# Latent attention: keys' masked copies on VectorE, the next batch's input a turn earlier, the keys' projection in two parts

### What does this kernel compute?

```python
kv_d, q_d = x @ kv_d_w, x @ q_d_w              # x: rmsnorm of the input, latents of 64
k_p = (kv_d @ k_u_w).reshape(b, s, NH, RD)
q_p = (q_d @ q_u_w).reshape(b, s, NH, RD)
v = (kv_d @ v_u_w).reshape(b, s, NH, HD)
k_r = apply_rope((x @ rope_k_w).reshape(b, s, NH, RD), cos, sin)
q_r = apply_rope((q_d @ rope_q_w).reshape(b, s, NH, RD), cos, sin)
k, q = concat([k_p, k_r]), concat([q_p, q_r])
scores = where(causal, einsum('bqhd,bkhd->bhqk', q, k) / 4, min)
out = einsum('bhqk,bkhd->bqhd', softmax(scores), v).reshape(b, s, H) @ o_w
```

### What does the change do?

The keys' masked copies are made by VectorE, right after the rotation, and no longer by ScalarE. In turns in which `now` or `after` is a latent batch, TensorE transposes the outputs of `before`, and VectorE divides them, ahead of the maxima of `now`. The keys' projection has two parts, with the maxima's transposes between them. For latent batches but the first, the input is transposed and copied at the end of the turn before (as `far`). ScalarE copies the values in the turn in which they are projected, and scales the input of `far` ahead of the exponentials. GpSimd takes the power for `far` ahead of the router's low part, and VectorE prepares it ahead of the rotation. One wait of TensorE on GpSimd's masking is dropped.

```diff
--- before.py
+++ after.py
@@ -248,6 +248,17 @@
         def at(buf, i):
             return buf[:, i, :] if isinstance(i, int) else buf[:, bass.ds(i, 1), :]
 
+        def early_t(far):
+
+            return far if far and far[0] is MLA0 and far[1] > 0 else None
+
+        def late_t(after):
+
+            return after if after and not early_t(after) else None
+
+        def latent_order(now, after):
+            return MLA0 in [t_[0] for t_ in (now, after) if t_]
+
         def router(old):
 
             if old and old[0] is MLA0:
@@ -505,10 +516,10 @@
                     masked(*now, 1)
                 if after and after[0] is XATTN0:
                     plus_bias(*after)
+                if far and far[0] is MLA0:
+                    a0(*far)
                 if router(old):
                     low(*router(old))
-                if far and far[0] is MLA0:
-                    a0(*far)
                 if before:
                     d2(*before)
 
@@ -580,10 +591,6 @@
                     if i == 0:
                         act.wait_ge(s_lam, 4)
                         act.activation(lam[:, 2:4], lam[:, 0:2], ACT.Exp).then_inc(s_lame, 1)
-                if ph is MLA0:
-                    wait(act, ph, "k_sb", i, 1)
-                    wait(act, ph, "st_ps", i - 1)
-                    head_pairs_and_one(i, raw[:, :, :])
                 if ph is XATTN0:
                     wait(act, ph, "k_ps", i, 1)
                     wait(act, ph, "st_ps", i - 1)
@@ -755,9 +762,9 @@
                     maps(now, before, after, far)
                     return
                 nxt, ahead = after[0] if after else None, far and far[0] is MLA0
-                if now:
+                if now and now[0] is not MLA0:
                     values(*now)
-                if after:
+                if late_t(after):
                     x_t(*after)
                 if before:
                     outputs(*before)
@@ -767,18 +774,22 @@
                     context_features(*after)
                 if ahead:
                     square(*far)
-                if after:
+                if after and nxt is not MLA0:
                     k_pairs(*after)
                 if nxt is XATTN0:
                     token_features(*after)
+                if nxt is MLA0:
+                    values(*after)
+                if ahead:
+                    scaled(*far)
                 if now:
                     weigh(*now, 0)
                     weigh(*now, 1)
                 if router(old):
                     router_xt(*router(old))
                     high(*router(old))
-                if ahead:
-                    scaled(*far)
+                if early_t(far):
+                    x_t(*far)
 
             def pair_tokens(ph, ps, sb_, banks, g, h):
 
@@ -889,6 +900,15 @@
                 wait(dve, ph, "st_ps", i - 1)
                 dve.tensor_tensor(raw[:, :, :], rope1[:, 0:KC, :], rope1[:, KC:2 * KC, :], ALU.add).then_inc(sems["k_sb"], 1)
                 dve.tensor_tensor(stat[:, i % 2, :, :], rope2[:, 0:KC, :], rope2[:, KC:2 * KC, :], ALU.add).then_inc(sems["q_sb"], 1)
+
+            def k_pairs(ph, i):
+
+                wait(dve, ph, "k_sb", i, 1)
+                wait(dve, ph, "st_ps", i - 1)
+                for r_ in range(2):
+                    ins = dve.tensor_scalar(mv[:, i % 2, :, r_, :], raw[:, :, :], CONST[:, C_MASK + r_:C_MASK + r_ + 1],
+                                            CONST[:, C_ONE + r_:C_ONE + r_ + 1], ALU.mult, ALU.add)
+                ins.then_inc(sems["mv_sb"], 1)
 
             def bits(ph, i):
 
@@ -1214,14 +1234,17 @@
                     logits(*router(older))
                 if old and "x_out" in old[0].fires:
                     x_out(*old)
+                if before and latent_order(now, after):
+                    divided(*before)
                 if now:
                     maxima_t(*now)
-                if before:
+                if far and far[0] is MLA0:
+                    a0(*far)
+                if before and not latent_order(now, after):
                     divided(*before)
                 if after and after[0] is MLA0:
                     rope(*after)
-                if far and far[0] is MLA0:
-                    a0(*far)
+                    k_pairs(*after)
                 if before and before[0] is not XATTN0:
                     o_t(*before)
                 if after and after[0] is ATTN0:
@@ -1404,16 +1427,16 @@
                         ins = mm(t1[:, c_, :], up[HI, 1, c_ * P:c_ * P + P], latT[HI, :])
                     ins.then_inc(sems["q_ps"], 1)
 
-            def keys(ph, i):
+            def keys(ph, i, part):
 
                 if ph is not MLA0:
                     return
                 free0(ph, i)
-                for part, w in enumerate((wv("wm_kx"), wv("wm_kr"))):
-                    for c_ in range(KC):
-                        for k in range(KC):
-                            mm(t0[:, KC * part + c_, :], w[:, k, c_ * P:c_ * P + P], xT[:, k, :],
-                               start=(part == c_ == k == 0), stop=False, skip_group_check=True)
+                w = wv("wm_kr" if part else "wm_kx")
+                for c_ in range(KC):
+                    for k in range(KC):
+                        mm(t0[:, KC * part + c_, :], w[:, k, c_ * P:c_ * P + P], xT[:, k, :],
+                           start=(part == c_ == k == 0), stop=False, skip_group_check=True)
 
             def f3(ph, i):
 
@@ -1468,7 +1491,6 @@
                 wait(pe, ph, "mv_sb", i, 1)
                 wait(pe, ph, "q_sb" if ph is MLA0 else "qk_a", i, 1)
                 wait(pe, ph, "exp", i)
-                wait(pe, ph, "sub", i)
                 if ph is MLA0 and i == 0:
                     pe.wait_ge(s_init, 2)
                 if ph is ATTN1:
@@ -1695,16 +1717,20 @@
                     scores_of(*now)
                 if before and router(older):
                     logits(*router(older))
-                if after:
+                if late_t(after):
                     a0(*after)
                 if before:
                     weighted(*before)
                 if after:
                     f1(*after)
-                    keys(*after)
+                    keys(*after, 0)
+                if before and latent_order(now, after):
+                    outputs(*before)
                 if now:
                     maxima_t(*now)
-                if before:
+                if after:
+                    keys(*after, 1)
+                if before and not latent_order(now, after):
                     outputs(*before)
                 if after:
                     f2(*after)
```

### What did one profiled run look like?

How to read it: one execution, slowest core, us unless ns; L and a number is a source line. 1 busy time by engine, 2 the same in 40 slices (tenths; PEclk the granted TensorE clock), 3 DMA queues, 4 the chain that set the end, 5 groups by cost and what they waited for, 6 DMA issues and landing times.

```text
span 782.1 us, 15872 instructions
## 1 busy us (share of the span) xinstructions
PE 698.7 (89%) x5756; PEld 564.2 (72%) x5756; DVE 517.4 (66%) x1066; ACT 327.9 (42%) x619; POOL 65.4 (8%) x110
## 2 busy tenths in 40 slices
PE   6999999978888878997699777699999999999995
PEld 4777778856675647885366455588888888888884
DVE  2566576645555647778476466577777777777776
ACT  2444556653545334342476533233333433333331
POOL 0000111110111220001133210000000000000001
PEclk9999999999999999999899998899999999999998
DMA  8500000000000003321000000434334334334421
GB/s 293 180 2 2 2 2 2 2 1 2 1 2 2 1 2 110 126 75 41 1 1 2 1 0 14 122 114 122 94 108 121 100 95 127 107 94 117 118 74 54
DMA packets 19791, 47.56 MB, mean 61 GB/s; under 512 B 3029, under 2 KB 7253, under 8 KB 19742
## 3 DMA queue, kind: packets, MB, share of 16 engines
q1 hardware_dynamic: 19742, 46.89, 20.0%
HBM read 45.53 MB, written 1.35 MB: 60 GB/s over the span
## 4 chain that ended last, share of the span: by engine, by line
PE 53%; DVE 7%; ACT 3%; issue 2%; POOL 0%; DVEq 0%; ACTq 0%; POOLq 0%
PE S L1316 17%; PE T L1316 17%; PE OB L1316 10%; PE M L1316 8%; DVE X L1172 1%; PE OB L1528 1%; DVE bst L1179 1%; PE OB L1537 1%; DVE O L1056 1%; ACT PR L786 0%; PE T L1463 0%; ACT PT L643 0%; DVE PT L1151 0%; DVE hidl L1160 0%; ACT OT L665 0%
## 5 line engine op out<-in xcount | busy, mean ns | idle before, releaser
L1316 PE MATMUL S<-blkl,hidh 128*128 128x256 f32 x328 | 93.8, 286 | 10.8 <-DVE hidl L1160 10.8
L717 ACT ACTIVATE hidh<-PT 128x512 fp32r<-128x512 f32 x82 | 51.9, 633 | 119.9 <-DVE PT L1155 119.9
L1316 PE MATMUL S<-blkh,hidh 128*128 128x256 f32 x328 | 93.3, 284 | 0.0
L1316 PE MATMUL S<-blkh,hidl 128*128 128x256 f32 x328 | 93.2, 284 | 0.0
L723 ACT ACTIVATE SM<-T 128x512 f32<-128x512 f32 x82 | 49.0, 598 | 100.1 <-PE T L1316 100.1
L1316 PEld LDWEIGHTS S<-blkl,hidh 128*128 128x128 f32 x328 | 62.9, 192 | 15.4 <-ACT hidh L717 12.0
L1022 DVE TENSOR_REDUCE mxp<-S 128x8 f32<-128x1024 f32 x48 | 56.6, 1221 | 21.1 <-PE S L1316 21.0
L1144 DVE SCALAR_TENSOR_TENSOR SM<-M,PR 128x512 f32<-128x512 f32 x40 | 27.7, 692 | 60.6 <-PE T L1316 49.5
L1316 PEld LDWEIGHTS S<-blkh,hidh 128*128 128x128 f32 x328 | 63.3, 193 | 3.4
L1316 PE MATMUL T<-HTl,blkh 128*128 128x512 f32 x164 | 65.6, 400 | 0.0
L1316 PE MATMUL T<-HTh,blkh 128*128 128x512 f32 x164 | 65.6, 400 | 0.0
(11 more groups left out here) (255 smaller groups left out, 1455.9 us busy)
## 6 DMA issues: line engine op xcount, KB each, us to landing
PR<-route_w SPq DMA_DIRECT2D x66, 256.0 KB, 3.8
blk<-in_blocks SPq DMA_DIRECT2D x41, 384.0 KB, 4.1
PR<-route_w SPq DMA_DIRECT2D x7, 512.0 KB, 4.0
CTXT<-in_ctxT SPq DMA_DIRECT2D x1, 1024.0 KB, 9.0
CTX<-in_ctx SPq DMA_DIRECT2D x1, 1024.0 KB, 11.8
out<-X SPq DMA_DIRECT2D x4, 256.0 KB, 2.2
X<-in_x SPq DMA_DIRECT2D x1, 768.0 KB, 6.9
w_qk<-in_w_qk SPq DMA_DIRECT2D x2, 256.0 KB, 3.7
```

Of the source, the lines that this page charges most:

```text
L717: act.activation(hidh[half][:, :], hidm[half][:, :], ACT.Copy).then_inc(s_hh, 1)
L1316: return pe.matmul(out_, lhsT, rhs, start=start, stop=stop, **kw)
```

### What were the times without the change?

| | |
|---|---|
| Time, median of 3 (range) | 784.34 us (783.64 to 784.51) |
| Profiled execution: its time, its span | 783.8 us, 782.1 us |
| Busy share: TensorE, VectorE, ScalarE, GpSimd | 89%, 66%, 42%, 8% |
| Granted TensorE clock, mean of the span | 0.974 |
| From the first batch's rotated keys (`raw`, 167.9 us) to the eighth's (263.5 us) | 95.6 us |
| In the stretch 168 to 264 us: TensorE, VectorE, ScalarE busy | 80.99, 54.93, 42.16 us of 96.00 |

### What was expected?

It took the latent layer as bound by a ring of hand-overs, no engine full: 9.4 us over seven turns plus 1.6 us in the first make 11 us, less half a microsecond for longer hand-overs, giving 773.8 us (770.5 to 779.0).

### What happened to the run time?

| | before | changed |
|---|---|---|
| Time, median of four runs each (range) | 783.99 us (780.37 to 784.51) | 773.17 us (768.45 to 776.15) |
| Profiled execution: its time, its span | 783.8, 782.1 us | 776.15, 774.4 us |

The account below looks back on a forecast made before the run.

Parts of the forecast that it names:

- a ring of hand-overs: Latent layer: no engine is full; a turn, from one pair of exponentials to the next, is hand-overs taking 13.72 us.
- 1.35 us in each of the seven turns: Latent turns with a batch behind them: second scores 0.9 us earlier plus 0.47 us of exponentials' wait; 9.4 us over seven.
- 1.6 us in the turn in which the first latent batch is projected: That turn has no causal mask; the exponentials' wait from 167.68 to 169.34 goes, counted as another 1.6 us.
- 0.47 was forecast: Each latent turn: exponentials no longer wait for ScalarE's masked copies, from the second scores' end at 250.73 to 251.20.
- half of the keys' projection behind the maxima: Latent turns on TensorE: with the transposed input made a turn earlier, this brings the maxima's transposes about 1.3 us earlier.
- the maxima's transposes set the pace: Latent turns: transposes about 1.3 us earlier, partly taken back by the division on VectorE, bring second scores about 0.9 us earlier.
- the wait one step late, at the latent projection: Maxima done at 244.24 are transposed only at 246.54, because the latent projection waits for the batch's transposed input.
- The forecast's case against itself: Copies cost VectorE 1.09 us, delay output projection and next scores; each turn about 0.5 us longer, 788 us; slower 0.03.
- nothing is given back later: Stages after the latent layer depend on it in full, so none of the 11 us gain is lost there.

### Why was the prediction right, and where a step of it failed?

The forecast was 773.8 us (770.5 to 779.0), and 773.17 us was measured. The sum held, in part by luck: several of its terms were off, and their errors cancelled.

**Right: the latent turns are a ring of hand-overs, and the gain comes from there.** A turn lasts from one batch's exponentials on ScalarE to the next batch's. The forecast counted 1.35 us in each of the seven turns that have a next batch to project, and 1.6 us in the turn in which the first latent batch is projected. Measured were 1.45 us in each of the four turns from the third to the seventh latent batch, the steady ones (13.72 to 12.27), and 1.70 us in the turn of the first. From the exponentials of the last but one cross-attention batch to those of the last latent batch it is 106.88 us where it was 117.98: 11.1 us less, and the medians differ by 10.8 us.

**The main cause: TensorE no longer waits for the next batch's input, and the exponentials no longer wait for the keys' masked copies.** A steady turn has three pieces. From the exponentials to TensorE's next first scores it took 2.06 us before and 2.09 us after; from the first scores to the second 10.02 and 8.94 us; from the second scores to the exponentials 1.64 and 1.24 us. That is 1.08 us less in the second piece, which is the input's, and 0.40 us less in the third, which is the copies'. The timeline of the kernel before, the first scores and the input's transposes:

```profile
239.54 1.02 PE L1316 MATMUL S<-negb,identb 128*128 128x512 bf16 x4 [1.17 <-ACT PT L643]
...
242.85 0.41 PE L1339 MATMUL M<-CONST,xcur 128*128 128x128 f32 x2 [0.67 <-ACT xcur L544]
```

and of the changed kernel:

```profile
229.20 0.38 PE L1362 MATMUL M<-CONST,xcur 128*128 128x128 f32 x2
...
229.92 1.02 PE L1339 MATMUL S<-negb,identb 128*128 128x512 bf16 x4 [0.34 <-ACT PT L650]
```

Before, TensorE idled 0.67 us for the scaled input between the two sets of scores. The power on GpSimd stood behind the router's low part, and the scaling on ScalarE behind the exponentials. Now the transposes stand ahead of the first scores, in time in which TensorE waits for the exponentials anyway. With the input's preparation put back as before on TensorE, ScalarE and GpSimd, and all else changed, a steady turn took 13.35 us and the kernel 778.17 us: 1.08 of the 1.45 us, and 5.0 of the 10.8. With only the transposes and their copy put back it was 12.54 us; so 0.27 us were the transposes' place, and the rest the wait in front of them, with the values' copy, which was not tried by itself.

The other wait is the exponentials' for the copies on ScalarE. With the copies moved and the input and the order as before, a steady turn took 13.35 us, 0.37 less than before (0.47 was forecast), and the kernel 778.49 us against 783.29. The input alone gave 12.68 us a turn and 780.76 us. In the profiled stretch the input alone took off 5.2 us, the copies alone 6.0 us, and both without the new order 11.5 us: the input is the larger part of a steady turn, but over the stretch the two weigh about the same, because the copies alone took 1.59 and 2.17 us off the two turns around the first latent batch.

**Wrong: half of the keys' projection behind the maxima, and so the maxima's transposes, were counted as a cause.** In the forecast the maxima's transposes set the pace: they were put 1.3 us earlier, by the input and by splitting the projection together, and that was to be worth 0.9 us. They did come 1.51 us earlier after the exponentials (9.06 to 7.55), and the second scores 1.05 us earlier (12.08 to 11.03), but not by the split. With the projection whole ahead of the transposes again, and the division of the batch before's outputs behind the scaled maxima on VectorE, the transposes came 0.45 us later than in the changed kernel, yet the second scores stood at 11.03 us in both, a steady turn took 12.27 us, the same, and the kernel 772.13 us. In the changed kernel TensorE is busy for all of the 8.94 us between its two sets of scores, so what counts there is its work and the waits, not the order. The forecast also placed the wait one step late, at the latent projection: this started at 244.20 us, right behind the matmuls with the values, when the transposed input had been there since 243.92; the wait was for the scaled input, ahead of the input's transposes. The order has a use in a steady turn only while the copies are on ScalarE, where the rotated keys then come earlier: with the input changed and the copies on ScalarE the turn was 12.31 us in the new order and 12.68 us in the old one.

**Wrong: the same gain was counted in seven turns.** In the kernel before, TensorE waits for the scaled input in the four steady turns only, 2.7 us in all. The turn to the third latent batch had no such wait and gained 0.73 us, half of the 1.35.

**Right: VectorE has room for the copies.** The forecast's case against itself was that they cost VectorE the 1.09 us that they cost ScalarE, delay the output's projection and with it the next scores, and make each turn 0.5 us longer. A pair takes 0.73 us on VectorE and ends at 240.11 us, when the exponentials begin (240.10). The output's projection does start later, 0.40 us behind the start of the exponentials where it was 0.25 us ahead of it; but TensorE still waits 0.34 us for the exponentials before the next scores, so these are not held up.

**Not foreseen: TensorE's clock gave in two turns and took in one.** In the kernel before, TensorE idles 3.82 us ahead of the first latent batch's scores, and these run slower. The timeline of the kernel before, TensorE alone:

```profile
171.50 1.45 PE L1316 MATMUL S<-negb,identb 128*128 128x512 bf16 x4 [3.82 <-ACT PT L643]
172.88 2.09 PE L1316 MATMUL S<-mv,stat 32*128 32x256 f32 x16
```

and of the changed kernel:

```profile
170.43 1.02 PE L1339 MATMUL S<-negb,identb 128*128 128x512 bf16 x4 [1.89 <-ACT PT L650]
171.38 1.15 PE L1339 MATMUL S<-mv,stat 32*128 32x256 f32 x16
```

The mean granted clock of that turn was 0.88 before and 1.00 after: at the lower of the clock's levels, 1.2 GHz, the same sixteen matmuls took 2.09 us, at 2.4 GHz 1.15 us. It was 0.87 or 0.88 in the turn to the first latent batch wherever the copies were on ScalarE, three kernels of three, with 3.12 to 3.82 us of idle time ahead of the scores, and 1.00 wherever they were on VectorE, five of five, with 1.89 or 2.26 us. The Trainium skill (TensorE: Matmul & The Clock Gate, Part 1: The HAM clock gate) says that the default is the throttled state and that activity releases it. In this turn the trace agrees: the slow matmuls stand behind the longer idle times. So this turn gained 2.53 us, not 1.35.

The next turn gained 2.37 us, and that was in part luck. Its clock was 0.88 before and 1.00 in the changed kernel's profile, but 0.87 or 0.88 in all six others, with the copies on either engine. With the order put back the same 1.78 us of idle time stood ahead of its scores as in the changed kernel, and it took 13.30 us at 0.87 where the changed kernel took 11.72: some 1.6 us of the gain are the clock's, and nothing shows that the change brings it.

The last latent turn lost 2.04 us, which the forecast counted as nothing. There is no next batch to fill TensorE there. The division ahead of the scaled maxima leaves it idle for 1.47 us, and in the profiled run the clock was low behind that, 0.87 on the mean of the turn. The timeline of the changed kernel:

```profile
261.16 1.87 PE L1339 MATMUL S<-negbT,identb 128*128 128x512 bf16 x4 [1.47 <-DVE moved L1051]
262.82 0.63 PE L1559 MATMUL OB<-CONST,O 128*128 128x128 f32 x2
263.38 1.68 PE L1339 MATMUL S<-moved,mv 32*128 32x128 f32 x32
```

and with the division behind:

```profile
261.21 1.02 PE L1339 MATMUL S<-negbT,identb 128*128 128x512 bf16 x4 [0.62 <-DVE moved L1051]
262.07 0.38 PE L1559 MATMUL OB<-CONST,O 128*128 128x128 f32 x2
262.38 1.17 PE L1339 MATMUL S<-moved,mv 32*128 32x128 f32 x32
```

That turn took 10.75 us with the division behind. With it ahead, and the same 1.47 us of idle time each time, it took 11.20 and 11.17 us at full clock (the transposes put back, the copies put back), and 12.76 us at the low clock: 0.45 us are the order's, 1.6 us the clock's. So two turns gained 2.2 us more than forecast, the last lost 2.04 us, and the turn to the third latent batch gained 0.62 us less: the sum came out better than its terms.

**Not contradicted: nothing is given back later by the change.** In the profiled runs the part behind the start of the last latent exponentials is 509.27 us after and 506.46 us before. But with the order put back, which changes nothing in the program behind the latent turns, it is 504.28 us. So this part varies by 5 us between two profiles with the same program there, and a smaller loss could not be seen in it. The medians differ by 10.8 us, the stretch by 11.1 us, which leaves no sign of a loss.

### What carries over to other kernels?

In a ring of hand-overs, look for the engine that has no gap: in the steady turns here only work and waits counted on it, and moving one of its pieces ahead of another brought nothing. Take out the waits in front of it instead, and look at the small links: here a power of 128 numbers stood behind another engine's unrelated work. What a part is worth depends on what stands beside it: moving the copies brought 0.41 us a turn in the old order (12.68 to 12.27 us) and 0.04 us in the new one (12.31 to 12.27). And an order that is free while the next batch fills the engine costs time in the last turn, where nothing does: 0.45 us here. Before a gain in one turn of one profile is put down to a change, look at the same turn in the other profiles and at its granted clock.

### What did the runs show of the hardware?

- TensorE's granted clock changes from one turn to the next, and the idle time just ahead does not settle it alone. In the turn to the first latent batch, pauses of 3.12 to 3.82 us were followed by the low clock, three of three, and pauses of 1.89 or 2.26 us by full clock, five of five. But 1.78 us in the turn to the second latent batch were followed by a mean clock of 1.00 in one profile and 0.87 in another, and 1.47 us in the last turn by 0.87 in two and 1.00 in two. A low spell cost some 1.6 us a turn (13.30 against 11.72 us, 12.76 against 11.20).
- The changed kernel's four runs lie between 768.45 and 776.15 us, at a mean granted clock between 0.976 and 0.968.
- A masked copy of 128x256 fp32 on VectorE, a multiplication and an addition with one number per partition each, took 405 ns. A bit operation with a constant on as many elements took 294 ns.
